# Second layer norm by squares on ScalarE and normalisation on VectorE, halves reordered, one expert page moved

**Profile.** One profiled execution on the slowest core, in us unless ns is written; L12 is line 12 of the kernel. 1 busy time (PEld: TensorE's weight loads), 2 busy tenths in 40 slices (PEclk: granted clock), 3 DMA queues, 4 the chain that ended last, 5 costly groups with the idle time before them and its releaser, 6 DMA issues.

```text
span 259.4 us, 4401 instructions; the slowest of 8 cores (255.0 to 259.4 us)
## 1 busy us (share of the span) xinstructions
PE 205.4 (79%) x1478; PEld 132.9 (51%) x1478; DVE 135.8 (52%) x343; ACT 73.6 (28%) x155; POOL 49.6 (19%) x85
## 2 busy tenths in 40 slices
PE   0289999965587679864999893967987798899991
PEld 0245565352344369622556462546676576248880
DVE  0487675899664462123455571221454555597443
ACT  0204254465435451020111200000100062214661
POOL 2169033356410000011000000002000002042552
PEclk9999999975979999977799998896799998865997
DMA  6999999999963704082999999999999980000134
GB/s 174 261 309 346 332 349 340 339 341 345 355 222 117 250 0 160 1 267 86 326 313 341 323 337 346 340 350 340 349 337 346 331 316 14 0 1 3 40 121 162
DMA packets 10149, 62.45 MB, mean 241 GB/s; under 512 B 1136, under 2 KB 1136, under 8 KB 3472
## 3 DMA queue, kind: packets, MB, share of 16 engines
q1 hardware_dynamic: 10128, 62.18, 70.9%
HBM read 57.98 MB, written 4.19 MB: 240 GB/s over the span
## 4 chain that ended last, share of the span: by engine, by line
PE 38%; DMA 7%; DVE 5%; issue 3%; ACT 2%; POOL 0%; DVEq 0%; POOLq 0%; SPq 0%; ACTq 0%
PE ps L1278 12%; DMA expert_page<-experts 7%; PE ps L1488 6%; PE ps L1293 5%; PE ps L1378 3%; PE ps L1359 2%; PE ps L1473 2%; PE ps L1310 2%; PE ps L1457 1%; PE ps L1258 1%; PE ps L1455 1%; DVE sg L1048 1%; ACT sg L917 1%; DVE hg L1054 1%; PE ps L1374 1%
## 5 line engine op out<-in xcount | busy, mean ns | idle before, releaser
L1278 PE MATMUL ps<-expert_page,hT 128*32 128x256 f32 x512 | 36.7, 430 | 6.3 <-DMA expert_page<-experts 5.9
L917 ACT ACTIVATE sg<-sg 128x512 f32<-128x512 f32 x16 | 10.1, 630 | 84.9 <-DVE sg L1048 84.9
L673 PE MATMUL ps<-nT,w 128*128 128x512 f32 x64 | 30.9, 634 | 1.2 <-DVE nT L495 1.2
L1278 PEld LDWEIGHTS ps<-expert_page,hT 128*32 128x32 f32 x512 | 19.8, 122 | 18.6 <-issue 12.6
L696 PE MATMUL ps<-n2T,mk 128*128 128x512 f32 x32 | 17.8, 708 | 7.9 <-DVE n2T L538 5.3
L1048 DVE TENSOR_TENSOR sg<-ps,bias 128x512 f32<-128x512 f32 x16 | 11.1, 692 | 24.7 <-PE ps L1278 24.6
L1293 PE MATMUL ps<-expert_page,hgT 128*32 128x256 f32 x256 | 18.5, 398 | 5.1 <-DVE hgT L1059 4.0
L673 PEld LDWEIGHTS ps<-nT,w 128*128 128x128 f32 x64 | 12.6, 205 | 15.1 <-issue 15.1
L657 PE MATMUL ps<-ident,n 128*128 128x128 f32 x64 | 10.1, 310 | 12.3 <-DVE n L486 11.3
L657 PEld LDWEIGHTS ps<-ident,n 128*128 128x128 f32 x64 | 8.8, 161 | 15.6 <-issue 15.6
L1488 PE MATMUL ps<-nv,pT 128*128 128x256 f32 x64 | 16.0, 402 | 0.0
(11 more groups left out here) (169 smaller groups left out, 316.8 us busy)
## 6 DMA issues: line engine op xcount, KB each, us to landing
expert_page<-experts SPq DMA_DIRECT2D x48, 1024.0 KB, 21.7
xt<-x SPq DMA_DIRECT2D x4, 512.0 KB, 11.3
x_kept<-xt SPq DMA_DIRECT2D x4, 512.0 KB, 13.7
xt<-x_kept SPq DMA_DIRECT2D x2, 1024.0 KB, 25.4
out<-xt SPq DMA_DIRECT2D x8, 256.0 KB, 2.3
comb_w<-comb_w SPq DMA_DIRECT2D x1, 1155.0 KB, 18.2
w<-mix_w SPq DMA_DIRECT2D x1, 1044.0 KB, 7.9
slot_w<-slot_w SPq DMA_DIRECT2D x1, 786.0 KB, 31.7
```

The costliest lines, as they stand in the source:

```text
L673: last = mm(ps[:, PROJ[u][e] + k, :], w[:, c, e * P:(e + 1) * P], t.nT[:, u % 2, c], start=(c == 0), stop=(c == C - 1))
L917: a.activation(t.sg[:, q], t.sg[:, q], ACT.Silu).then_inc(sem.ug_silu, 1)
L1278: last = mm(ps[ROWS * j:ROWS * (j + 1), UG + q, n * D:(n + 1) * D], t.hT[:, c, e * ROWS:(e + 1) * ROWS], w[:, c, j * D:(j + 1) * D], start ...
```

**Timings so far.**

- times: 260.51 and 267.66 us
- profiled execution: 260.92 us, span of the slowest core 259.4 us
- busy share of the span: PE 79%, VectorE 52%, ScalarE 28%, GpSimd 19%
- moved by DMA: 62.45 MB, mean 241 GB/s; 341 to 345 GB/s in full stretches
- first phase: 0 to about 110 us
- slot attention's end: 110 to 120.8 us
- experts: 120.8 us to about 210 us
- combining attention: the rest

**Task.**

```python
# x: (16, 1024, 256) float32
x = x + _layernorm(scan_mixer(_layernorm(x)))      # x1 = x + y; z, h~ = projections; h = scan(1 - z, z * h~)
x = x + _layernorm(ffn(_layernorm(x)))             # n2 = layernorm(x1) is the second layer norm
# ffn: 16 slots attend over the 1024 tokens (dispatch), 16 experts of 256x1024x3 weights work on
# one slot each, then every token attends over the 16 slots (combine)
def _layernorm(x, eps=1e-05):
    m = mean(x); v = var(x)
    return (x - m) / sqrt(v + eps)
```

**Modification.** Residual sums of all four halves go to VectorE. For halves 0 to 2 ScalarE squares x1 minus the mean of x (that x1 has the same mean) and accumulates the squares; GpSimd makes mean square plus epsilon and takes the power -0.5. Half 3 keeps `bn_stats`. Normalisation goes to VectorE. The order of the steps on VectorE, ScalarE and TensorE changes. Page 22 now lies over `p_early` and is loaded with pages 20 and 21; the tiles that lay there move. Seventeen-page start, experts and combining attention are as before, except for filler matmuls (`busy`) around the slot attention and a table warm-up for Exp.

```diff
-    place = [...] + [at["xt"], at["xt"] + page, at["w"], at["n2"], at["n2"] + page, at["slot_w"]]
+    place = [...] + [at["xt"], at["xt"] + page, at["w"], at["n2"], at["n2"] + page, at["p_early"]]
...
             sp.wait_ge(sem.u_done, B)
-            load_matrix(sp, sem, pages, 20, experts)
-            load_matrix(sp, sem, pages, 21, experts)
+            for m in range(20, PAGES):
+                load_matrix(sp, sem, pages, m, experts)
...
             def scale_x1(u):
-                pool.wait_ge(sem.x1_var, u + 1)
-                g.tensor_tensor(t.x1_r[:, u, 0], t.x1_v[:, u, 0], t.mhalf[:, 0:HT], ALU.pow).then_inc(sem.x1_pow, 1)
-                pool.wait_ge(sem.x1_pow, u + 1)
-                g.tensor_tensor(t.x1_r[:, u, 1], t.x1_v[:, u, 1], t.x1_r[:, u, 0], ALU.mult).then_inc(sem.x1_norm, 1)
+                if u < U - 1:
+                    pool.wait_ge(sem.x1_squared, u + 1)
+                    g.tensor_scalar(t.x1_v[:, u, 0], t.x1_v[:, u, 0], 1.0 / D, EPS, ALU.mult, ALU.add).then_inc(sem.x1_mean, 1)
+                    pool.wait_ge(sem.x1_mean, u + 1)
+                else:
+                    pool.wait_ge(sem.x1_var, 1)
+                g.tensor_tensor(t.x1_r[:, u], t.x1_v[:, u, 0], t.mhalf[:, 0:HT], ALU.pow).then_inc(sem.x1_norm, 1)
...
-            def norm_x1(u):                                    # ScalarE
-                act.wait_ge(sem.x1_norm, u + 1)
+            def square_x1(u):
+                act.wait_ge(sem.x1_ready, u + 1)
+                if u >= 2:
+                    act.wait_ge(sem.hh_done, 2 * U)
                 for j in range(HT):
-                    last = a.activation(t.n2[:, u // 2, u % 2 * HT + j], X[:, u // 2, u % 2 * HT + j], ACT.Identity,
-                                        scale=t.x1_r[:, u, 0, j:j + 1], bias=t.x1_r[:, u, 1, j:j + 1])
-                last.then_inc(sem.n2_ready, 1)
+                    last = a.activation(t.n2[:, u // 2, u % 2 * HT + j], X[:, u // 2, u % 2 * HT + j], ACT.Square,
+                                        bias=t.x_v[:, u, 1, j:j + 1], accum_out=t.x1_v[:, u, 0, j:j + 1])
+                last.then_inc(sem.x1_squared, 1)
...
             normed_h(0)
-            gates(2)
+            gates(2, [0])
+            square_x1(0)
+            gates(2, [1])
             gates(3)
             normed_h(1)
-            norm_x1(0)
+            a.activation(t.warm[:, :], t.zero[:, :], ACT.Exp)
             keep_n2T(0)
+            square_x1(1)
             normed_h(2)
-            norm_x1(1)
+            normed_h(3)
             keep_n2T(1)
-            normed_h(3)
-            norm_x1(2)
+            square_x1(2)
             keep_n2T(2)
-            norm_x1(3)
+            exponentials(0)
             keep_n2T(3)
-            exponentials(0)
...
+            def residual(u):                                   # VectorE
+                dve.wait_ge(sem.y_ready, u + 1)
+                v.tensor_tensor(X[:, u // 2, half(u)], X[:, u // 2, half(u)], t.y[:, :], ALU.add).then_inc(sem.x1_ready, 1)
+            def norm_x1(u):
+                dve.wait_ge(sem.x1_norm, u + 1)
+                dve.wait_ge(sem.x1_ready, u + 1)
+                for j in range(HT):
+                    last = v.tensor_scalar(t.n2[:, u // 2, u % 2 * HT + j], X[:, u // 2, u % 2 * HT + j],
+                                           (t.x1_v if u == U - 1 else t.x_v)[:, u, 1, j:j + 1], t.x1_r[:, u, j:j + 1],
+                                           ALU.add, ALU.mult)
+                last.then_inc(sem.n2_ready, 1)
...
+            residual(0)
             recurrence(2)
             stats_h(1)
-            stats_x1(0)
-            recurrence(3)
+            recurrence(3, [0])
+            norm_x1(0)
+            recurrence(3, [1])
+            residual(1)
+            keep_n2T(0)
             stats_h(2)
-            stats_x1(1)
-            keep_n2T(0)
             stats_h(3)
-            stats_x1(2)
+            norm_x1(1)
+            residual(2)
             keep_n2T(1)
-            residual(dve, v, U - 1).then_inc(sem.x1_last, 1)
+            residual(3)
             stats_x1(3)
             smallest(0)
-            keep_n2T(2)
+            norm_x1(2)
+            norm_x1(3)
             smallest(1)
             guard(0)
+            keep_n2T(2)
             keep_n2T(3)
...
+            transposed_x1(0, (sem.y_ready, 1))                 # TensorE
             tokens_of_h(2, (sem.y_ready, 2))
-            transposed_x1(0, (sem.y_ready, 1))
             tokens_of_h(3, *gated(8))
             scores(0, *gated(7))
             transposed_x1(1, *kept2(1))
             scores(1, (sem.y_ready, 4))
             transposed_x1(2, *kept2(2))
+            transposed_x1(3, (sem.y_ready, 3))
             scores(2, *kept2(3))
-            transposed_x1(3, (sem.y_ready, 3))
             scores(3, *kept2(4))
             probabilities(0)
             weighted_sums(0, 0)
+            weighted_sums(0, 1)
             probabilities(1)
-            weighted_sums(0, 1)
...
-            sp.wait_ge(sem.ot_kept, 1)
-            load_matrix(sp, sem, pages, PAGES - 1, experts)
...
+            busy(2)                                            # slot phase, TensorE; busy(n): n matmuls of 128x256
             pe.wait_ge(sem.slot_loaded, 48)
...
             last.then_inc(sem.ao_done, 1)
+            busy(2)
             pe.wait_ge(sem.ao_kept, 1)
...
             last.then_inc(sem.o_done, 1)
+            busy(7)
```

More of the change, by code:

```diff
@@ L58 @@
 SEMAPHORES = """
-x_loaded0 x_loaded1 x_loaded2 x_loaded3 y_ready w_loaded slot_loaded x1_ready x1_last ident_built zeroed consts_built
-x_var x_pow tn_done n_pool h_var h_pow h_norm x1_var x1_pow x1_norm hh_done z_done b_made h_scanned z_sig a_sig
+x_loaded0 x_loaded1 x_loaded2 x_loaded3 y_ready w_loaded slot_loaded x1_ready x1_squared x1_mean ident_built zeroed
+consts_built x_var x_pow tn_done n_pool h_var h_pow h_norm x1_var x1_norm hh_done z_done b_made h_scanned z_sig a_sig
 n2_ready t2_done s_done t2_act shift_made ptr_done p_made u_half p_kept0 nbz_made tn_act tn_dve mk_done c_kept n_dve
@@ L115, in sbuf_plan @@
     half, page = 4096, 8192
-    for n, size in (("ident", 512), ("hmask", 512), ("selrow", 512), ("zero", 32), ("mhalf", 32), ("small", 1664),
+    for n, size in (("ident", 512), ("hmask", 512), ("selrow", 512), ("zero", 32), ("mhalf", 32), ("small", 3648),
                     ("chain", 704), ("xt", 16384), ("page0", 17 * page), ("n2", 2 * page), ("n2T", 2 * page),
@@ L121, in sbuf_plan @@
     place = [at["page0"] + k * page for k in range(17)] + [at["xt"], at["xt"] + page, at["w"], at["n2"],
-                                                               at["n2"] + page, at["slot_w"]]
+                                                               at["n2"] + page, at["p_early"]]
     got = {}
@@ L162, in sbuf_plan @@
         ("x_st", [P, U, HT, 6], F32), ("x_mv", [P, U, HT, 2], F32), ("x_v", [P, U, 2, HT], F32), ("x_r", [P, U, HT], F32),
-        ("h_v", [P, U, 2, HT], F32), ("h_r", [P, U, 2, HT], F32), ("x1_v", [P, U, 2, HT], F32), ("x1_r", [P, U, 2, HT], F32),
+        ("h_v", [P, U, 2, HT], F32), ("h_r", [P, U, 2, HT], F32), ("x1_v", [P, U, 2, HT], F32), ("x1_r", [P, U, HT], F32),
         ("c", [P, 2], F32), ("mn", [P, B, 2, 2], F32), ("mnc", [P, B, 2], F32), ("shift", [P, B, 2], F32),
         ("sums", [P, B, 2, 2], F32), ("total", [P, B, 2], F32), ("rcp", [P, B, 2], F32))
-    run(at["p_early"], at["p_early"] + page, ("sg", [P, 2, 2 * D], F32), ("hg", [P, 2, D], F32), ("hgT", [P, 2, D], F32))
-    run(at["p_early"] + half, at["p_early"] + page, ("ao", [P, H // 4, TOK], F32), ("sq_bo", [TOK, D], F32),
+    run(at["slot_w"], at["UT"], ("sg", [P, 2, 2 * D], F32), ("hg", [P, 2, D], F32), ("hgT", [P, 2, D], F32))
+    run(at["small"], at["chain"], ("ao", [P, H // 4, TOK], F32), ("sq_bo", [TOK, D], F32),
         ("o", [TOK, D], F32), ("oln", [TOK, D], F32))
     run(at["chain"], at["xt"], ("o_st", [TOK, 6], F32), ("o_mv", [TOK, 2], F32), ("o_v", [TOK, 2], F32),
-        ("o_r", [TOK, 1], F32), ("warm", [P, 1], F32), ("oT", [P, C, TOK], F32), ("o2T", [P, C, TOK], F32))
+        ("o_r", [TOK, 1], F32), ("warm", [P, 1], F32), ("warm2", [P, 1], F32), ("oT", [P, C, TOK], F32), ("o2T", [P, C, TOK], F32))
     run(place[9], place[11], ("comb_w", [P, columns(COMB)], F32), ("kbA", [P, B, C, HC, na], F32),
@@ L244, in columns_of @@
         return slice(u % 2 * HS, (u % 2 + 1) * HS)
-    def residual(eng, engine, u):
-        eng.wait_ge(sem.y_ready, u + 1)
-        return engine.tensor_tensor(X[:, u // 2, half(u)], X[:, u // 2, half(u)], t.y[:, :], ALU.add)
     with nc.Block() as block:
@@ L268, in _ @@
             for u in range(U):
[L269 to L272, removed]
+                sp.wait_ge(sem.x1_ready, u + 1)
                 sp.dma_start(x1_kept[u // 2].rearrange("p (j d) -> p j d", d=D)[:, half(u)], X[:, u // 2, half(u)]) \
@@ L329, in norm_h @@
                 g.tensor_tensor(t.h_r[:, u, 1], t.h_v[:, u, 1], t.h_r[:, u, 0], ALU.mult).then_inc(sem.h_norm, 1)
```

(27 more changed lines are left out.)

**Effect.** New time over old: 0.9674, so faster.

The changed kernel takes 252.61 us (median of 11 runs, 251.58 to 258.79) against 264.74 us (median of 10, 260.49 to 268.85) beside it. The ratio of undisturbed runs is 0.9674, 95% interval 0.9651 to 0.9698.

The account below looks back on a forecast made before the run. The expert-page stream was taken as the bound from about 121 to 212 us, and before it a chain of waits between engines. 5 + 1.5 + 1.5 = 8 us, taken as 7 from near 260.7: 253.5 us expected, range 248.5 to 260.

Parts of the forecast that it names:

- The first phase, about 5 us: Up to the first phase's end: three statistics passes off VectorE, sums off GpSimd and reordered weighted sums gain about 5 us.
- The first normalised half: Second layer norm: with no second statistics pass before VectorE's late copy, this half is ready about 3 us earlier.
- the first scores: Start of the scores, which wait for VectorE's late copy at 61.10 us: about 5 us earlier.
- as was said of halves 2 and 3: Later halves of the first phase: ScalarE's squares and their readouts give back part of the gain, no size given.
- the weighted sums' order: End of the first phase: reordered weighted sums are counted within the gain of about 5 us.
- Page and fillers, 1.5 us each: Earlier page request starts the refill stream sooner, 1.5 us; fillers keep TensorE's clock up, 1.5 of a possible 3 us.
- The way to be slower: Seven half-clock fillers take 6 us in a 3.4 us wait, squares delay ScalarE: 263 us; slower by over 2%, chance 0.04.
- The deduction of 1 us for waits not seen: Whole kernel: the sum of 8 us was taken as 7 because the hand-followed order ignores waits that can't be seen.

**Why the prediction was right, and which terms were mis-sized.**

The forecast was 253.5 us, and the kernel takes 252.61 us, 0.9674 of the time before, about 8.5 us less. (The forecast's own sum, 260.7 less 7, is 253.7.) The first phase is measured from the start of the last projection to the start of the second copy of the phase's result.

**Main cause.** Of the gain, 6.4 us come from the first phase, which takes a core 57.9 us before and 51.5 us changed. They need two parts of the change together: the new order of the phase's last steps, and the rest, which is statistics by squares on ScalarE, sums and normalisation on VectorE, and the orders further up that go with them. With the new order of the last steps alone in the kernel before, the phase took 55.8 us; with the rest alone and the last steps in the old order 57.0 us. One alone gives 2.1 or 0.9 us, both 6.4 us. The 0.9 us is a little low: the first transposes of probabilities started 1.6 us earlier (37.0 and 38.6 us after the last projection), and on five of six cores the weighted sums behind them then met a stretch with a clock of 0.57 to 0.65.

The reason stands in the timelines. The new order puts the transposes of half 3 ahead of the scores of half 2, so that the scores of both run as one block of 7.1 us and the first exponentials lie beside it; but then that block can't start before half 3 is normalised. With only the order new ScalarE delivered it 28.8 us after the last projection's start (79.56 and 50.8 us in the trace), in the changed kernel VectorE 22.6 us after it (72.64 and 50.0 us). The block began at 29.9 and 25.6 us, 4.3 us apart, which is all of 55.8 less 51.5 us. Of the 6.2 us by which half 3 was earlier 1.9 us are lost: in the changed kernel VectorE finds the smallest scores and the shift before it copies halves 2 and 3 for TensorE. In the old order an earlier half 3 is of little use: its transposes queue behind the scores of half 2, ScalarE waited 6.37 us for them, and the exponentials came behind a table load of 1.28 us.

**The first phase, about 5 us, was right in direction and sized too small (6.4 us).** It was put down to VectorE dropping three statistics passes and to the cheaper sum. Putting the statistics back on VectorE lengthened the phase by 4.0 us. On that chip the kernel was then hardly faster than before (0.9971, 0.9922 to 1.0019; undisturbed cores, those with a mean granted clock above 0.895, 2.0 us shorter), and 3.0 us slower on such cores than the changed kernel with only the last page asked for late. Putting the sums back on GpSimd lengthened the phase by 3.2 us. The forecast priced the sum by its own row, 2.35 against 1.23 us, and missed what it does to its neighbour: a scan of VectorE beside the sum took 3.03 us before and 3.47 us with the sums put back, against 1.28 us alone, and VectorE's copy for the first scores stands behind it. The first normalised half came 3.2 us earlier, as forecast (about 3), and the first scores 5.9 us earlier from the last projection (5.2 against 11.1 us), where about 5 was forecast. The lead then shrank to 3.6 us at the last scores, as was said of halves 2 and 3, but that ScalarE's squares take it is not shown: in the changed kernel the scale of half 2 was ready at 69.1 us, and VectorE, busy with half 3's statistics and the smallest scores, began to normalise at 69.97 us. What wasn't said is that the order wins the lead back, to 6.4 us; the forecast named only the weighted sums' order, and gave it no term of its own.

Three things in the first phase were not taken apart: the normalisation on VectorE, ScalarE's earlier work on the scan's output of half 3, and TensorE's clock. The first scores took 5.08 us at 0.72 of the clock before and 3.67 us at 1.00 changed; what that gives to the phase no run shows.

**Page and fillers, 1.5 us each, were right in kind and together sized a little too high.** From the first phase's end to the last expert's first layer a core takes 98.7 us without both, as before, and 96.4 us with both on the same chip: 2.3 us, where 3 was forecast. Putting the page late gave 97.0 us, taking the fillers away 97.6 us and both 97.7 us, on another chip and with cores more than 3 us apart, so the split between them stays open. The clock did what was hoped for: the output projection ran at 1.90 us instead of 3.55 us, and the first expert at 1.00 of the clock, where it was 0.50 before and 0.50 again without the fillers.

**The way to be slower, fillers at half clock that overrun their wait, didn't happen:** the seven last took 3.29 us at the full clock, in a wait of 3.4 us.

**The deduction of 1 us for waits not seen was not needed.** The sum was 8 us and 7 were taken; the parts measured are 6.4 and 2.3 us, 8.7 in all, and the combining attention took the same (50.8 and 50.7 us from the last first layer to the end). The first phase sized 1.4 us too small and the deduction add up to 2.4 us of gain not counted, and 0.7 us too much for page and fillers happen to stand against them. The gain ahead of the expert stream did arrive at the end: the stream's full DMA began earlier by about as much and ended at about 205 instead of 213 us. One thing stays open: on one chip the kernel with the new first phase, but the old page and no fillers, was 6.1 us shorter than the kernel before on undisturbed cores, on another only 3.9 us, though its first phase was about 51.5 us on both.

The Trainium skill, "SBUF — State Buffer", section "Who interferes with whom", says that a VectorE instruction with two on-chip inputs contends with a GpSimd instruction that reads on-chip memory, and that the order of issue decides which of them is blocked. The trace of the kernel before agrees: the sum started first (53.41 us, the scan at 53.82 us), and the scan ended 1.09 us after it (56.85 and 55.76 us), near its 1.28 us alone. With the sums put back the scan ended 1.08 us after the sum too (55.59 and 54.51 us), but there the scan's row starts first, by 0.05 us (52.12 and 52.17 us), and still it was the scan that waited; the measurement decides, so from the starts of two rows alone one can't tell which will wait.

**What to carry to other kernels.**

Two changes to one chain can be worth much less apart than together: the order of the last steps gave 2.1 us and the earlier halves 0.9 us, both gave 6.4 us. So follow an item through each queue that it passes, and ask what it waits behind when it is early. When an operation is moved off GpSimd, count also the VectorE instructions that ran beside it. Filler matmuls are worth trying where the next real work runs at half the clock and the wait holds them at the full clock: here they fitted (3.29 us in 3.4 us) and the work behind them ran at 1.00 and not at 0.50, but their share in the 2.3 us that they gave with the earlier page was not resolved.

**What the runs showed of the hardware that wasn't expected.**

- A scan of 128x512 on VectorE took 1.28 us alone, and when GpSimd added two on-chip tiles at the same time 3.03 us (the sum started 0.4 us earlier) and 3.47 us (they started together).
- A table load of ScalarE took 1.28 us, and the activation behind it began 0.01 us after its end (83.42 us, 1.28 us, then 84.71 us). The Trainium skill, "ScalarE: Activation LUTs", section "What ACT_TABLE_LOAD costs", gives about 1.28 us for the load and a further 1.38 us of drain. The load agrees with the trace; a drain of that length isn't seen here, neither between it and the activation nor ahead of it, where ScalarE's copy had ended at 83.40 us.
- The first phase of the changed kernel repeats to 0.1 us (51.4 to 51.5 us on all of its eight cores), and on undisturbed cores of other runs with the same first phase it was within 0.4 us of that but for five cores with 53 us, while the stretch from there to the last expert's first layer spreads over 3 us between cores (95.9 to 99.3 us). A part read from the first phase is resolved far better than the whole kernel's time.
